# Turning half of the probabilities by VectorE's 32x32 squares and a trip through DRAM, in a two-layer cross-attention kernel

## The chip, the cores and the metric

The kernel runs on the 8 NeuronCores of one Trainium2 chip. 64 batches are shared out, 8 to a core, with no traffic between the cores. The metric is the device time of the slowest core in microseconds, lower is better.

## What is computed

Two layers, each of three parts on x (64 x 128 x 128), with a context of 64 x 77 x 96. All is float32. Cut to one part:

```python
def _attn(xq, xc, Wq, Wk, Wv, Wo, bo):          # 16 heads of 64
    q = (xq @ Wq).reshape(B, N, HEADS, D_HEAD)
    k = (xc @ Wk).reshape(B, S, HEADS, D_HEAD)
    v = (xc @ Wv).reshape(B, S, HEADS, D_HEAD)
    attn = softmax(einsum('bnhd,bshd->bhns', q, k) * D_HEAD ** -0.5)
    return einsum('bhns,bshd->bnhd', attn, v).reshape(B, N, HEADS * D_HEAD) @ Wo + bo

x = _attn(_ln(x, g1, b1), _ln(x, g1, b1), ...) + x     # self, 128 keys
x = _attn(_ln(x, g2, b2), context, ...) + x            # cross, 77 keys
x = _geglu_ff(_ln(x, g3, b3), Wp, bp, Wf, bf) + x      # 128 -> 2 x 512 -> 128
```

## The kernel before

Each core takes its 8 batches through the self phase, the cross phase and the feed-forward part of layer 0, then the same in layer 1. The unit of work in the attention is four heads of a batch, `q` = 0 to 3 within the batch and `k` counted through: 4 units a batch, 32 a phase, 64 a layer, 128 in all. Time is cut in steps `S`, one unit a step. Every engine has its own loop over all steps and does in step S its share of several units at once, each with a lag: scores and their maximum of unit S (TensorE `make_scores`, VectorE), exponentials, sums and reciprocals of unit S - 1 (`EXP_LAG`; ScalarE `exponentials`, VectorE), and on GpSimd the product of the two. In step S the probabilities of unit S - 3 (`T_LAG`) are turned by TensorE into the PSUM bank `tr_ps` (`turn_probs`, L640) and copied by ScalarE to `pt` (`copy_turned`, L785). Turning is needed because the second product sums over the keys, which have to lie on the partitions. When unit S - 4 (`PV_LAG`) is the last of its batch, `weigh_values` (L657) multiplies all 16 heads by the values, in two halves of 8 heads, into the two banks `ot_ps`; VectorE copies both to `ot` (L934). One step later `project` (L670) multiplies `ot` by the output weights into `y_ps`, which is the bank of half 0, and VectorE adds the result to x (`residual`).

So the four steps of a batch differ. I count them by S modulo 4: in step 3 the batch is weighed, in step 0 it is projected, steps 1 and 2 have the values of a coming batch. Around the units stand items, preparatory products with three banks `it_ps` in turn: "w" (products of weights and keys; ScalarE copies a high part `w_hi`, VectorE subtracts a low part `w_lo`, L821), "v" (values, copied by VectorE, L830), "x" (rows turned after the norm), "p" and "a" (weights, feed-forward). The class `Plan` puts each of them into a step by a table; within a step the order is scores, the first item, turning, weighing, projection, the other items, late items.

Each engine works in order. An instruction that waits for a semaphore holds up all that stands behind it on its engine. A head of `pt` turned by TensorE is kept in a ring of five units (`TRING`), the probabilities in a ring of four (`PRING`), scores in two banks. DMAs are issued by SyncE, which in the kernel before does nothing but load weights, context and x, and store the result.

Products of the attention's scores run as three passes over split float32 (`three`, L505 to L507); weighing, projection and turning run on plain float32.

Of the kernel before, what the change touches and what calls it, by code (L numbers as in the profile page):

```python
# [5 lines left out]
F32 = mybir.dt.float32  # L6
# [11 lines left out]
UPB = HEADS // HG  # L18
LAYERS = 2
# [4 lines left out]
VRING, PRING, TRING = 2, 4, 5  # L24
# [27 lines left out]
class Attention:  # L52

    def __init__(self, n, group, keys, kv_dim, heads_per_item):
        self.n, self.G, self.J, self.E, self.HI = n, group, keys, kv_dim, heads_per_item
        self.JP = keys + keys % 2
        self.GJ = group * self.JP
        self.groups = B // group
        self.w_items = HEADS // heads_per_item  # L60

# [8 lines left out]
class Plan:  # L70
# [13 lines left out]
    def __init__(self):  # L84
# [10 lines left out]
        for L in range(LAYERS):  # L95
# [12 lines left out]
            for g in range(1, SELF.groups):  # L108
# [6 lines left out]
                for s, count in enumerate((0, 0, 3, 1, 0, 2, 2, 0)):  # L115
# [100 lines left out]
def block_kernel(nc, x_in, ctx_in, wqk, wv, wo, bo, par, w1, w2, out):  # L216
# [20 lines left out]
    with ctx:  # L237
# [38 lines left out]
        pt = sb("pt", [P, TRING, HG * P])  # L276
# [43 lines left out]
        turned, pt_s = sem("turned"), sem("pt_s")  # L320

        pv, ot_s, y_half = sem("pv"), sem("ot_s"), sem("y_half")
# [17 lines left out]
        HI_NO = {it: i for i, it in enumerate(it for it in no if it[0] in "pw")}  # L340

# [16 lines left out]
        def resid_before(L, n, b):  # L358

            return residual_no(L, n, b) - B + 1  # L360

        @block.sync
        def _(sp):
# [29 lines left out]
            for L in range(LAYERS):  # L393

                sp.wait_ge(item_made, done("p", L, 0, 1, 1))
                load_raw(L, 1, 0)
                load_raw(L, 1, 1)

                splits_done(("wv", L, 0, 1))
                if L:  # L400
                    sp.wait_ge(ff_y, L * B)
                load_wv(L, 1)
                if L:

                    sp.wait_ge(y_half, 2 * att_batch(L, 0, 0))
                    load_wo(L, 1)

                sp.wait_ge(item_made, done("p", L, 1, 1, 1))
                sp.dma_start(raw_f, w1[L]).then_inc(f1_in, 16)
                if L + 1 < LAYERS:  # L410
                    splits_done(("wv", L, 1, 1))
                    load_wv(L + 1, 0)

                    sp.wait_ge(y_half, 2 * att_batch(L, 1, 0))
                    load_wo(L + 1, 0)

                    splits_done(("f1", L, 0, 1))
                    load_raw(L + 1, 0, 0)
                    load_raw(L + 1, 0, 1)
# [82 lines left out]
        def _(pe):  # L502
# [128 lines left out]
            def turn_probs(L, n, b, q, k):  # L631
                J = PHASES[n].J
                pe.wait_ge(probs_normed, k + 1)
                if L and n == 0 and b == 0 and q == 0:
                    pe.wait_ge(resid, residual_no(L - 1, 2, B - 1) + 1)
                if k:

                    pe.wait_ge(pt_s, k)
# [4 lines left out]
            def weigh_values(L, n, b, q, k):  # L643

                J, ab, R = PHASES[n].J, att_batch(L, n, b), residual_no(L, n, b)
                pe.wait_ge(pt_s, k + 1)
                pe.wait_ge(ot_s, 2 * ab)
# [6 lines left out]
                for half in range(2):  # L654
                    for h in range(half * HEADS // 2, (half + 1) * HEADS // 2):
                        u, t, col = k - UPB + 1 + h // HG, h % HG, h % (HEADS // 2) // 2 * P
                        ins = nc.tensor.matmul(ot_ps[half][DH * (h % 2):DH * (h % 2) + DH, col:col + P],  # L657
                                               v_sb[0:J, ab % VRING, h * DH:(h + 1) * DH],
                                               pt[0:J, u % TRING, t * P:(t + 1) * P], start=True, stop=True)
                    ins.then_inc(pv, 1)  # L660

            def project(L, n, b, q, k):
                ab = att_batch(L, n, b)
                if b == 0:
                    pe.wait_ge(wo_in, 16 * (2 * L + n + 1))
                for half in range(2):
                    pe.wait_ge(ot_s, 2 * ab + half + 1)
# [5 lines left out]
            def ff_project(L, b, chunks=range(FC)):  # L673
                if b == 0 and L == 0:
                    pe.wait_ge(f2_in, 16)
                if chunks[0] == 0 and (b >= FG or b % 2 == 0):

                    if b < FG:
                        pe.wait_ge(*((pt_s, (L + 1) * LAYER_UNITS) if b == 0 else (ot_s, (L + 1) * LAYER_UNITS // 2)))
# [16 lines left out]
            for S in STEPS:  # L696
# [7 lines left out]
                if unit:  # L704
                    turn_probs(*unit)
                unit = unit_at(S - PV_LAG)
                if unit and unit[3] == UPB - 1:
                    weigh_values(*unit)
# [24 lines left out]
        def _(act):  # L733
# [34 lines left out]
            def exponentials(L, n, b, q, k):  # L768
                ph = PHASES[n]
                act.wait_ge(nmax_s, k + 1)  # L770
                if k >= PRING:
                    act.wait_ge(turned, k - PRING + 1)
# [243 lines left out]
```

## Time and profile before

| | us |
|---|---|
| median of 3 runs | 452.55 (452.33 to 452.59) |
| the profiled execution's own time | 452.26 |
| its span, first to last instruction, slowest core | 450.5 |
| the other cores' spans | 449.2 to 450.2 |
| TensorE busy | 438.4 (97%) |
| ScalarE busy | 332.3 (74%) |
| VectorE busy | 320.3 (71%) |
| GpSimd busy | 171.4 (38%) |

### The profile page before, as it was taken

What the parts mean: (1) busy time and instruction counts of PE and PEld (TensorE: products, weight loads), DVE (VectorE), ACT (ScalarE), POOL (GpSimd) and SP (SyncE); (2) the same over time, 40 slices, a digit from 0 to 9 for tenths busy, and PEclk for the clock granted to TensorE, in tenths of its full rate; (3) what the DMA queues carried; (4) which work ended last, traced back from release to release, by engine and by line L of the source; (5) the groups of instructions that cost most, each with busy time, mean ns of one, the idle gap of its engine ahead of it and who ended that gap; (6) DMA issues with size and microseconds to landing.
All of it is one profiled execution on the core that took longest, in us unless ns stands there. A gap on an engine that the chain in (4) does not pass through costs nothing.

```text
span 450.5 us, 10660 instructions; the slowest of 8 cores (449.2 to 450.5 us)
## 1 busy us (share of the span) xinstructions
PE 438.4 (97%) x3702; PEld 392.4 (87%) x3702; DVE 320.3 (71%) x780; ACT 332.3 (74%) x1343; POOL 171.4 (38%) x220
## 2 busy tenths in 40 slices
PE   8999999999999999999999999999999999999997
PEld 8878898888998997888988889898899899888897
DVE  3979687687767666765779776768876776676564
ACT  2787888778888877875368978787888788676722
POOL 2445643432324553431222545333423334434320
PEclk9999999999999999999999999999999999999999
DMA  7910000003001002000022000000100000000001
GB/s 202 265 37 0 2 2 1 0 3 95 1 10 39 2 2 95 1 1 2 1 83 82 1 2 1 1 1 2 49 1 2 1 2 2 0 2 1 1 1 48
DMA packets 4661, 11.81 MB, mean 26 GB/s; under 512 B 1344, under 2 KB 1856, under 8 KB 4608
## 3 DMA queue, kind: packets, MB, share of 16 engines
q1 hardware_dynamic: 4608, 11.13, 8.2%
q8 instruction: 30, 0.49, 0.4%
q14 instruction: 23, 0.19, 0.1%
HBM read 10.61 MB, written 0.52 MB: 25 GB/s over the span
## 4 chain that ended last, share of the span: by engine, by line
PE 86%; DVE 5%; ACT 5%; issue 2%; POOL 1%; ACTq 0%; POOLq 0%; DVEq 0%
PE ot_ps L657 13%; PE ot_ps L670 12%; PE tr_ps L640 11%; PE it_ps L505 9%; PE it_ps L507 8%; PE it_ps L506 8%; PE sc_ps L505 7%; PE sc_ps L506 5%; PE sc_ps L507 5%; ACT probs L774 3%; PE tr_ps L685 2%; PE ot_ps L685 2%; PE it_ps L525 1%; PE it_ps L563 1%; DVE xn L891 1%
## 5 line engine op out<-in xcount | busy, mean ns | idle before, releaser
L492 POOL TENSOR_TENSOR probs<-probs,rrec 128x308 f32<-128x308 f32 (+1 forms) x128 | 111.7, 873 | 213.2 <-DVE rrec L926 213.0
L774 ACT ACTIVATE probs<-sc_ps,nmax 128x128 f32<-128x128 f32 (+1 forms) x512 | 171.4, 357 | 6.4 <-DVE nmax L902 6.1
L774 ACT ACTIVATION_READ_ACCUMULATOR probs<-sc_ps,nmax 128x1 f32 x512 | 110.3, 215 | 0.0
L785 ACT COPY pt<-tr_ps 77x512 f32<-77x512 f32 (+1 forms) x128 | 75.7, 591 | 40.8 <-PE tr_ps L640 40.4
L821 DVE TENSOR_TENSOR w_lo<-it_ps,w_hi 128x312 fp32r<-128x312 f32 (+1 forms) x128 | 73.5, 584 | 28.8 <-ACT w_hi L748 27.4
L748 ACT CAST w_hi<-it_ps 128x312 fp32r<-128x312 f32 (+1 forms) x128 | 64.2, 506 | 30.8 <-PE it_ps L507 27.8
L902 DVE TENSOR_REDUCE nmax<-sc_ps 128x4 f32<-128x308 f32 (+1 forms) x128 | 73.5, 575 | 7.3 <-PE sc_ps L507 6.0
L640 PE MATMUL tr_ps<-ident,probs 128*128 128x128 f32 (+1 forms) x512 | 77.3, 273 | 0.2
L640 PEld LDWEIGHTS tr_ps<-ident,probs 128*128 128x128 f32 (+1 forms) x512 | 62.8, 143 | 8.5 <-issue 1.0
L657 PE MATMUL ot_ps<-pt,v_sb 128*64 128x128 f32 (+1 forms) x1024 | 63.0, 276 | 0.0
L670 PE MATMUL ot_ps<-wo_sb,ot 128*128 128x128 f32 x512 | 62.4, 275 | 0.0
L657 PEld LDWEIGHTS ot_ps<-pt,v_sb 128*64 128x64 f32 (+1 forms) x1024 | 55.2, 137 | 5.7 <-issue 5.7
L670 PEld LDWEIGHTS ot_ps<-wo_sb,ot 128*128 128x128 f32 x512 | 59.7, 192 | 0.0
L505 PE MATMUL sc_ps<-w_hi,xt_hi 128*128 128x312 f32 (+1 forms) x128 | 52.2, 408 | 4.6 <-ACT probs L774 3.8
L934 DVE COPY ot<-ot_ps 128x512 f32<-128x512 f32 x64 | 42.9, 685 | 11.1 <-PE ot_ps L657 10.6
L830 DVE COPY v_sb<-it_ps 128x512 f32<-128x512 f32 (+1 forms) x64 | 43.4, 681 | 3.0 <-PE it_ps L507 1.6
L506 PE MATMUL sc_ps<-w_lo,xt_hi 128*128 128x312 f32 (+1 forms) x128 | 45.0, 352 | 0.0
L507 PE MATMUL sc_ps<-w_hi,xt_lo 128*128 128x312 f32 (+1 forms) x128 | 44.9, 351 | 0.0
L505 PE MATMUL it_ps<-xt_hi,a_hi 128*128 128x256 f32 x128 | 38.5, 301 | 2.0 <-DVE xt_lo L854 0.9
L507 PE MATMUL it_ps<-xt_hi,a_lo 128*128 128x256 f32 x128 | 36.1, 282 | 0.0
L506 PE MATMUL it_ps<-xt_lo,a_hi 128*128 128x256 f32 x128 | 36.0, 281 | 0.0
L505 PEld LDWEIGHTS sc_ps<-w_hi,xt_hi 128*128 128x128 f32 x128 | 24.1, 189 | 13.4 <-ACT probs L774 6.1
(96 smaller groups left out, 699.3 us busy)
## 6 DMA issues: line engine op xcount, KB each, us to landing
raw<-in_wqk SPq DMA_DIRECT2D x4, 512.0 KB, 5.4
wo_sb<-in_wo SPq DMA_DIRECT2D x4, 512.0 KB, 7.4
raw<-in_wqk SPq DMA_DIRECT2D x4, 448.0 KB, 7.8
hid<-in_wv SPq DMA_DIRECT2D x2, 512.0 KB, 6.7
raw<-in_w SPq DMA_DIRECT2D x2, 512.0 KB, 4.0
hid<-in_wv SPq DMA_DIRECT2D x2, 384.0 KB, 6.8
f_sb<-in_w SPq DMA_DIRECT2D x1, 512.0 KB, 12.3
bo_bc<-in_bo SPq DMA_DIRECT2D x1, 384.0 KB, 10.2
```

The source lines that it names most:

```text
L492: nc.gpsimd.tensor_tensor(pr, pr, rrec[:, k % PRING, :].unsqueeze(2).to_broadcast([P, HG, J]), ALU.mult).then_inc(probs_normed, 1)
L505: nc.tensor.matmul(out_, l_hi, r_hi, start=True, stop=False)
L506: nc.tensor.matmul(out_, l_hi, r_lo, start=False, stop=False)
L507: return nc.tensor.matmul(out_, l_lo, r_hi, start=False, stop=True)
L640: ins = nc.tensor.transpose(tr_ps[0:J, t * P:(t + 1) * P], probs[:, k % PRING, t, 0:J], ident[:])
L657: ins = nc.tensor.matmul(ot_ps[half][DH * (h % 2):DH * (h % 2) + DH, col:col + P], v_sb[0:J, ab % VRING, h * DH:(h + 1) * DH], pt[0:J, u % ...
L670: ins = nc.tensor.matmul(y_ps[:, 0:P], ot[:, half, ch, :], wo_sb[:, n, c, :], start=(c == 0), stop=(c == CHUNKS - 1))
L748: nc.scalar.copy(w_hi[:, w_slot(g), cols], src[:, 0:ph.HI * ph.GJ]).then_inc(item_hi_s, 1)
L774: ins = nc.scalar.activation(probs[:, k % PRING, t, 0:ph.J], sc_ps[k % 2][:, t * ph.JP:t * ph.JP + ph.J], ACT.Exp, bias=nmax[:, k % PRING, ...
L785: nc.scalar.copy(pt[0:J, k % TRING, :], tr_ps[0:J, :]).then_inc(pt_s, 1)
L821: nc.vector.tensor_tensor(w_lo[:, w_slot(g), cols], src[:, 0:ph.HI * ph.GJ], w_hi[:, w_slot(g), cols].bitcast(F32), ALU.subtract).then_inc ...
L902: nc.vector.tensor_reduce(nmax[:, k % PRING, :], sc_ps[k % 2][:, 0:HG * ph.JP].rearrange("p (h j) -> p h j", h=HG)[:, :, 0:ph.J], AX.X, AL ...
```

## The change

The first two units of each batch (q = 0 and 1, heads 0 to 7, which are half 0) are no longer turned by TensorE. VectorE transposes their probabilities in squares of 32x32 into `sq`. That turns each square but leaves it at its place on the partitions. When both units are done, SyncE stores `sq` to a scratch tensor in DRAM, `turns`, waits until it has landed, and loads it back as `pt_sq` with the squares at their right places, one DMA for each 32 keys: four in the self phase (512 KB stored, 512 KB loaded), three in the cross phase (384 KB and 320 KB). Two units of each batch (q = 2 and 3, half 1) go through TensorE and `pt` as before.

`weigh_values` stands last in its step on TensorE, takes half 1 first and waits for the loads (`moved`) ahead of half 0. The copy of half 0 from PSUM goes to ScalarE, at the end of its step; VectorE keeps half 1. `project` waits for half 0's copy, then for half 1's. The weight loads on SyncE are issued at fixed steps now, between the trips. The "w" items of the self phase are spread otherwise over the eight steps of two batches.

```diff
+BY_SQUARES = 2
+BY_PE = UPB - BY_SQUARES
...
-                for s, count in enumerate((0, 0, 3, 1, 0, 2, 2, 0)):
+                for s, count in enumerate((0, 0, 2, 1, 1, 1, 2, 1)):
...
+        def copy_weighed(engine, copy, ab, half):
+
+            engine.wait_ge(pv, 2 * ab + HALF_NO[half] + 1)
+            if ab:
+                engine.wait_ge(y_half, 2 * (ab - 1) + half + 1)
+            copy(ot[:, half, :, :], ot_ps[half][:].rearrange("p (c n) -> p c n", n=P)).then_inc(ot_s[half], 1)
+        HALF_NO = (1, 0)
...
+            def move_squares(L, n, b):
+
+                ab = att_batch(L, n, b)
+                sp.wait_ge(squares_turned, (ab + 1) * BY_SQUARES)
+                squares = PHASES[n].squares
+                if ab:
+                    sp.wait_ge(moved, moved_by(ab - 1))
+                sp.dma_start(turns[:, 0:squares], sq[:, 0:squares].rearrange("p j h c -> p j (h c)")).then_inc(stored, 16)
+                sp.wait_ge(stored, 16 * (ab + 1))
+                if ab:
+                    sp.wait_ge(pv, 2 * ab)
+                for j in range(squares):
+                    rows = min(SQUARE, (PHASES[n].J - j * SQUARE + 15) // 16 * 16)
+                    sp.dma_start(pt_sq[j * SQUARE:j * SQUARE + rows].rearrange("c i h x -> c i (h x)"),
+                                 turns[:, j].rearrange("(i c) x -> c i x", i=SQUARES)[0:rows]).then_inc(moved, 16)
...
+                unit = unit_at(S - T_LAG)
+                if unit and unit[3] == BY_SQUARES - 1:
+                    move_squares(*unit[:3])
...
-                for half in range(2):
+                for half in (1, 0):
+                    if half == 0:
+                        pe.wait_ge(moved, moved_by(ab))
                     for h in range(half * HEADS // 2, (half + 1) * HEADS // 2):
-                        u, t, col = k - UPB + 1 + h // HG, h % HG, h % (HEADS // 2) // 2 * P
+                        u, t, col = h // HG, h % HG, h % (HEADS // 2) // 2 * P
+                        turned_h = pt_sq[0:J, :, h, :] if u < BY_SQUARES else pt[0:J, u - BY_SQUARES, t * P:(t + 1) * P]
...
                 unit = unit_at(S - T_LAG)
-                if unit:
+                if unit and unit[3] >= BY_SQUARES:
                     turn_probs(*unit)
...
                 for it in plan.rest.get(S, ()):
                     item(it)
+                if weighed and weighed[3] == UPB - 1:
+                    weigh_values(*weighed)
...
+                if unit and unit[3] == UPB - 1:
+                    copy_weighed(act, nc.scalar.copy, att_batch(*unit[:3]), 0)
...
+            def turn_squares(L, n, b, q, k):
+
+                ab, squares = att_batch(L, n, b), PHASES[n].squares
+                dve.wait_ge(probs_normed, k + 1)
+                if q == 0 and ab:
+                    dve.wait_ge(stored, 16 * ab)
+                nc.vector.transpose(sq[:, 0:squares, HG * q:HG * (q + 1), :].rearrange("p j t c -> p t j c"),
+                                    probs[:, k % PRING, :, 0:squares * SQUARE].rearrange("p t (j c) -> p t j c", c=SQUARE)
+                                    ).then_inc(squares_turned, 1)
...
+                unit = unit_at(S - T_LAG)
+                if unit and 0 < unit[3] < BY_SQUARES:
+                    turn_squares(*unit)
                 unit = unit_at(S - PV_LAG)
                 if unit and unit[3] == UPB - 1:
...
+                    copy_weighed(dve, nc.vector.tensor_copy, att_batch(*unit[:3]), 1)
...
+                unit = unit_at(S - T_LAG)
+                if unit and unit[3] == 0:
+                    turn_squares(*unit)
```

Three places of the order, all in the late cross phase of layer 0, steps 3 and 0 of a batch. First TensorE, before: step 3 with its scores, four transposes, 16 heads weighed, then turned rows (an "x" item of the same step), step 0 with scores, four transposes and the beginning of the projection.

```order
L507 MATMUL sc_ps<-w_hi,xt_lo 128x312
L640 MATMUL tr_ps<-ident,probs 77x128 [waits pt_s,probs_normed]
L640 MATMUL tr_ps<-ident,probs 77x128 x3
L657 MATMUL ot_ps<-pt,v_sb 64x128 [waits resid,item_out,ot_s,pt_s]
L657 MATMUL ot_ps<-pt,v_sb 64x128 x15
L563 MATMUL it_ps<-ident,xn 128x128 [waits normed_rows,item_out]
...
L507 MATMUL sc_ps<-w_hi,xt_lo 128x312
L640 MATMUL tr_ps<-ident,probs 77x128 [waits pt_s,probs_normed]
L640 MATMUL tr_ps<-ident,probs 77x128 x3
L670 MATMUL ot_ps<-wo_sb,ot 128x128 [waits ot_s]
```

The same stretch of TensorE now.

```order
L557 MATMUL sc_ps<-w_hi,xt_lo 128x312
L711 MATMUL ot_ps<-pt,v_sb 64x128 [waits resid,ot_s1,item_out,ot_s0,pt_s]
L711 MATMUL ot_ps<-pt,v_sb 64x128 x7
L711 MATMUL ot_ps<-pt_sq,v_sb 64x128 [waits moved]
L711 MATMUL ot_ps<-pt_sq,v_sb 64x128 x7
L613 MATMUL it_ps<-ident,xn 128x128 [waits normed_rows,item_out]
...
L557 MATMUL sc_ps<-w_hi,xt_lo 128x312
L725 MATMUL ot_ps<-wo_sb,ot 128x128 [waits ot_s0]
```

Eight transposes are gone from the two steps, and the second half of the weighing waits for the loads. Second ScalarE, before: exponentials and copies of turned units in turn.

```order
L774 ACTIVATE probs,rsum<-sc_ps,nmax 128x77 [waits turned,nmax_s]
L774 ACTIVATE probs,rsum<-sc_ps,nmax 128x77 x3
L785 COPY pt<-tr_ps 77x512 [waits pv,turned]
L774 ACTIVATE probs,rsum<-sc_ps,nmax 128x77 [waits turned,nmax_s]
L774 ACTIVATE probs,rsum<-sc_ps,nmax 128x77 x3
```

ScalarE now, where the first two rows are the exponentials of step 3 and the rows behind the copy `ot<-ot_ps` those of step 0, which belong to the unit scored in step 3.

```order
L830 ACTIVATE probs,rsum<-sc_ps,nmax 128x77 [waits turned,nmax_s]
L830 ACTIVATE probs,rsum<-sc_ps,nmax 128x77 x3
L389 COPY ot<-ot_ps 128x512 [waits y_half,pv]
L830 ACTIVATE probs,rsum<-sc_ps,nmax 128x77 [waits turned,nmax_s]
L830 ACTIVATE probs,rsum<-sc_ps,nmax 128x77 x3
L830 ACTIVATE probs,rsum<-sc_ps,nmax 128x77 [waits squares_turned,nmax_s]
```

The copy of the weighed half 0 stands ahead of the exponentials of the next step. Third VectorE, before, steps 3 and 0.

```order
L902 TENSOR_REDUCE nmax<-sc_ps 128x4 [waits scores]
L926 RECIPROCAL rrec<-rsum 128x4 [waits exps]
L934 COPY ot<-ot_ps 128x512 [waits y_half,pv] x2
L902 TENSOR_REDUCE nmax<-sc_ps 128x4 [waits scores]
L926 RECIPROCAL rrec<-rsum 128x4 [waits exps]
L863 TENSOR_TENSOR x<-x,ot_ps 128x128 [waits x_biased,y_half]
```

VectorE now, the same steps.

```order
L972 TENSOR_REDUCE nmax<-sc_ps 128x4 [waits scores]
L996 RECIPROCAL rrec<-rsum 128x4 [waits exps]
L389 COPY ot<-ot_ps 128x512 [waits y_half,pv]
L950 STREAM_TRANSPOSE sq<-probs 128x4x3x32 [waits stored,probs_normed]
L972 TENSOR_REDUCE nmax<-sc_ps 128x4 [waits scores]
L996 RECIPROCAL rrec<-rsum 128x4 [waits exps]
L950 STREAM_TRANSPOSE sq<-probs 128x4x3x32 [waits probs_normed]
L923 TENSOR_TENSOR x<-x,ot_ps 128x128 [waits x_biased,y_half]
```

One of the two copies is gone; q = 0 is turned at the end of step 3, q = 1 in step 0 behind the maximum of the new scores and the reciprocal.

## Rows read from the trace of the kernel before

**Rows 1.** The page: busy time by engine, and the chain's shares by line
```profile
PE 438.4 (97%) x3702; PEld 392.4 (87%) x3702; DVE 320.3 (71%) x780; ACT 332.3 (74%) x1343; POOL 171.4 (38%) x220
...
PE ot_ps L657 13%; PE ot_ps L670 12%; PE tr_ps L640 11%; PE it_ps L505 9%; PE it_ps L507 8%; PE it_ps L506 8%; PE sc_ps L505 7%; PE sc_ps L506 5%; PE sc_ps L507 5%; ACT probs L774 3%; PE tr_ps L685 2%; PE ot_ps L685 2%; PE it_ps L525 1%; PE it_ps L563 1%; DVE xn L891 1%
```

**Rows 2.** The chain that ended last, in order of time: start us, us, what (weighings)
```profile
50.60 1.90 PE ot_ps L657 x32
...
63.23 1.90 PE ot_ps L657 x32
...
76.50 1.90 PE ot_ps L657 x32
...
118.03 1.90 PE ot_ps L657 x32
...
128.98 1.90 PE ot_ps L657 x32
...
140.49 1.90 PE ot_ps L657 x32
...
151.87 1.90 PE ot_ps L657 x32
...
162.36 1.90 PE ot_ps L657 x32
...
171.80 1.90 PE ot_ps L657 x32
...
181.22 1.90 PE ot_ps L657 x32
...
191.05 1.90 PE ot_ps L657 x32
...
200.46 1.90 PE ot_ps L657 x32
...
211.44 1.90 PE ot_ps L657 x32
```

**Rows 3.** The timeline about a weighing in the cross phase: start, duration in us
```profile
172.10 0.61 ACT L785 COPY pt<-tr_ps 77x512 f32<-77x512 f32 x1
...
172.57 0.36 ACT L774 ACTIVATE probs<-sc_ps,nmax 128x77 f32<-128x77 f32 x1
...
173.63 0.41 PE L505 MATMUL sc_ps<-w_hi,xt_hi 128*128 128x312 f32 x1
173.69 0.24 ACT L774 ACTIVATION_READ_ACCUMULATOR probs<-sc_ps,nmax 128x1 f32 x1
...
174.17 0.60 PE L640 MATMUL tr_ps<-ident,probs 128*77 128x128 f32 x4
...
174.61 1.95 PE L670 MATMUL ot_ps<-wo_sb,ot 128*128 128x128 f32 x16
```

**Rows 4.** The page's costliest groups: the copy of a weighed half
```profile
L934 DVE COPY ot<-ot_ps 128x512 f32<-128x512 f32 x64 | 42.9, 685 | 11.1 <-PE ot_ps L657 10.6
```

**Rows 5.** The timeline in the self phase: two heads of a "w" item
```profile
73.76 0.29 PE L505 MATMUL it_ps<-xt_hi,a_hi 128*128 128x256 f32 x1
...
74.12 0.28 PE L505 MATMUL it_ps<-xt_hi,a_hi 128*128 128x256 f32 x1
```

**Rows 6.** DMA issues, median us from issue to landing
```profile
raw<-in_w SPq DMA_DIRECT2D x2, 512.0 KB, 4.0
...
x<-in_x SPq DMA_DIRECT2D x2, 128.0 KB, 5.0
...
out_y<-x SPq DMA_DIRECT2D x1, 256.0 KB, 2.0
out_y<-x SPq DMA_DIRECT2D x2, 128.0 KB, 1.9
```

**Rows 7.** The timeline of SyncE's issues at the start
```profile
0.72 0.39 SPq L372 DMA_DIRECT2D x<-in_x  x1
1.16 0.42 SPq L366 DMA_DIRECT2D raw<-in_wqk  x1
```

More of the change, by code:

```diff
@@ L23 @@
 PS_BANK = 512
-VRING, PRING, TRING = 2, 4, 5
+VRING, PRING = 2, 4
+SQUARE, SQUARES = 32, 4
 IBANKS = 3
@@ L60, in __init__ @@
         self.w_items = HEADS // heads_per_item
+        self.squares = -(-keys // SQUARE)
 SELF = Attention(0, 2, P, P, 2)
@@ L319, in block_kernel @@
         scores, nmax_s, exps, recips, probs_normed = sem("scores"), sem("nmax_s"), sem("exps"), sem("recips"), sem("probs_normed")
-        turned, pt_s = sem("turned"), sem("pt_s")
-        pv, ot_s, y_half = sem("pv"), sem("ot_s"), sem("y_half")
+        turned, pt_s, squares_turned, stored, moved = sem("turned"), sem("pt_s"), sem("squares_turned"), sem("stored"), sem("moved")
+        pv, y_half = sem("pv"), sem("y_half")
+        ot_s = [sem(f"ot_s{i}") for i in range(2)]
         gate, gelu, ff_y = sem("gate"), sem("gelu"), sem("ff_y")
@@ L340, in block_kernel, with turned_by_pe, wait_probs_free, moved_by @@
         HI_NO = {it: i for i, it in enumerate(it for it in no if it[0] in "pw")}
+        def turned_by_pe(k):
+            return k // UPB * BY_PE + max(0, k % UPB + 1 - BY_SQUARES)
+        def wait_probs_free(engine, k):
+            if k % UPB < BY_SQUARES:
+                engine.wait_ge(squares_turned, k // UPB * BY_SQUARES + k % UPB + 1)
+            else:
+                engine.wait_ge(turned, turned_by_pe(k))
+        def moved_by(ab):
+            return 16 * sum(PHASES[bb // B % 2].squares for bb in range(ab + 1))
         def ff_y_ps(b):
@@ L645, in weigh_values @@
                 J, ab, R = PHASES[n].J, att_batch(L, n, b), residual_no(L, n, b)
-                pe.wait_ge(pt_s, k + 1)
-                pe.wait_ge(ot_s, 2 * ab)
+                pe.wait_ge(pt_s, turned_by_pe(k))
+                for half in range(2):
+                    pe.wait_ge(ot_s[half], ab)
                 if R:
@@ L703, in _ @@
                 unit = unit_at(S - T_LAG)
-                if unit:
+                if unit and unit[3] >= BY_SQUARES:
                     turn_probs(*unit)
                 unit = unit_at(S - PV_LAG)
-                if unit and unit[3] == UPB - 1:
-                    weigh_values(*unit)
+                weighed = unit
                 unit = unit_at(S - Y_LAG)
@@ L771, in exponentials @@
                 if k >= PRING:
-                    act.wait_ge(turned, k - PRING + 1)
+                    wait_probs_free(act, k - PRING)
                 for t in range(HG):
@@ L780, in copy_turned @@
                 J = PHASES[n].J
-                act.wait_ge(turned, k + 1)
-                if k >= TRING:
-                    act.wait_ge(pv, (k - TRING) // 2 + 1)
-                nc.scalar.copy(pt[0:J, k % TRING, :], tr_ps[0:J, :]).then_inc(pt_s, 1)
+                act.wait_ge(turned, turned_by_pe(k))
+                if k >= UPB:
+                    act.wait_ge(pv, 2 * att_batch(L, n, b))
+                nc.scalar.copy(pt[0:J, q - BY_SQUARES, :], tr_ps[0:J, :]).then_inc(pt_s, 1)
             for S in STEPS:
@@ L797, in _ @@
                 unit = unit_at(S - T_LAG)
-                if unit:
+                if unit and unit[3] >= BY_SQUARES:
                     copy_turned(*unit)
-                for it in plan.late.get(S - 1, []) + plan.rest.get(S, []):
+                unit = unit_at(S - PV_LAG)
+                late = plan.late.get(S - 1, []) + plan.rest.get(S, [])
+                for it in late:
                     item_hi(it)
+                if unit and unit[3] == UPB - 1:
+                    copy_weighed(act, nc.scalar.copy, att_batch(*unit[:3]), 0)
         @block.vector
```

79 lines of the change are left out of this document (42 added, 37 removed).

## The prediction

> **What bounds the kernel now.** I read the page first. TensorE is busy 97% of the span and its lines make up nearly the whole of the chain that ended last; the transposes of the probabilities alone (L640) are 11% of it [rows 1]. VectorE (71%) and ScalarE (74%) have room, and the DMA queues are nearly idle after the start. So time taken off TensorE's list is time gained, as long as nobody makes TensorE wait for something else. Then I read the chain in order of time and picked one row a batch, the one that weighs the values (L657). The distance from row to row is the period of a batch: in the self phase 12.63 and 13.27 us in turn (50.60, 63.23, 76.50), 10.95 for its last batch (118.03 to 128.98), in the cross phase 11.51, 11.38, 10.49, 9.44, 9.42, 9.83, 9.41 and 10.98 [rows 2]. The reader is to see that the cross batches get short, because the preparatory products run out there. Last I read the timeline of one short cross batch, for what each engine does about the weighing [rows 3].
>
> **Removed.** Per batch 8 of 16 transposes. Four start at 174.17 and the next work of TensorE at 174.61 (L670); the chain has such a group at 11% of the span over 128 units, which is 0.38 us each, the timeline 0.44 [rows 1, 3]. I take 0.44: 0.88 us a batch, 28 us over the 32 batches of both layers, if nothing else comes last. That is the floor, about 424 us. ScalarE loses two copies of 0.47 us (start to start, 172.10 to 172.57) and gets one back from VectorE [rows 3]; VectorE loses one copy of 0.685 us [rows 4] and gets two transposes of 32x32 squares. No row shows that operation; 128x512 elements should cost at least what the copy of as many costs without PSUM's share, 0.5 us, and at most twice the copy. I take 0.65 us for a self unit and 0.5 for a cross one. Both engines keep room: VectorE's balance is +0.6 us a batch of over 9.
>
> **Moved.** In the self phase one weight item goes from the third step of the even batches to the odd ones. Three of its six matmuls take 0.36 us (73.76 to 74.12), the item 0.72 [rows 5]. Over two batches it cancels; singly TensorE's need becomes 13.27 - 0.88 - 0.72 = 11.7 and 12.63 - 0.88 + 0.72 = 12.5 us.
>
> **Added, and where I expect the stall.** The squares of q=1 are turned in the step after the weighing of the batch ahead, and half 0 of their own batch cannot be weighed before they have been to DRAM and back. This closes a loop from the end of one weighing (0) to the end of the next, and in-order queues make it long. (1) ScalarE now copies half 0 at the end of the step, and the exponentials of that step's unit stand behind it. In the kernel before they started while TensorE was still weighing (172.57 against the next scores at 173.63) [rows 3]. Now: 0.15 to wake, 0.47 for the copy, 1.36 for four exponentials (172.57 to the end of the read at 173.93): 1.98. (2) VectorE's reciprocal waits for these, and the turning of q=1 stands behind the reciprocal: 0.27 with its waking (an estimate, since it has four elements a partition) and 0.5, so 2.75. In the self phase the exponentials and the turning run over 128 keys in place of 77; I add 0.1 and 0.15, which gives 3.0. (3) The store. Rows: 256 KB lands in 2.0 us, 128 KB in 1.9, loads of 512 KB in 4.0 with nothing else under way [rows 6]. The cross store is 384 KB: at least 2.2, at most 4.0, I take 3.0; the self store of 512 KB at least 2.4, at most 4.0, I take 3.5. (4) The loads. SyncE issues them 0.44 to 0.47 us apart (0.72, 1.16) [rows 7], so the last of three starts 0.93 after the first and the last of four 1.4. Each is 64 or 128 KB: at least 1.9, at most the 5.0 us that such loads took in the crowd of the start [rows 6]; the queue is otherwise empty here, so I take 2.2. With 0.1 for each of two wakings of SyncE the round trip is 6.33 us in the cross phase (5.2 to 10) and 7.3 in the self phase (5.9 to 10.6). (5) 0.1 to wake TensorE and half a weighing, 0.95 of 1.90 [rows 2].
> The loop is 2.75 + 6.33 + 0.1 + 0.95 = 10.15 us in the cross phase and 3.0 + 7.3 + 0.1 + 0.95 = 11.35 in the self phase.
>
> The trip's price could also be had from the Trainium skill, "DMA: Bandwidth & Descriptors", Measured under Bandwidth: its rule asks for transfers of 1 MiB or more, and calls those under 64 KB bound by descriptors. The pieces here are far under it; the busy time it lists for 64 KB, 0.95 us, lies below the landing times of [rows 6], so by it I would estimate no more than the sum has.
>
> **Sum.** A batch takes the longer of TensorE's need and the loop. Cross phase, need = period before less 0.88: 10.63, 10.50, and then the loop of 10.15 in place of 9.61, 8.56, 8.54, 8.95, 8.53 and 10.10. Against before this gives +0.88, +0.88, +0.34, -0.71, -0.73, -0.32, -0.74, +0.83: together 0.4 us gained. Most of what the removal gives there goes into waiting. Self phase: 11.7 and 12.5 are over 11.35, but in the odd batches a low part of an item stands ahead of the reciprocal (about a copy and a subtraction, 1.0 us), so 12.35 is nearly as long: three pairs gain 1.76 each, 5.3; the last batch goes from 10.95 to 11.35, -0.4; the first gains about 0.4, since its start is bound by the loads. Together 5.3. A layer gains 5.7, both 11.5 us. Against the profiled execution's own 452.26 us that is 440.8; its time is 0.3 under the median of 452.55, which is nothing here. TensorE will wait 1.2 to 1.6 us in each of the short cross batches.
>
> Hidden at no cost: the weight loads on the same queue (two of 512 KB at most between two trips; each is issued when its own wait is over, about a step ahead of the next store, and would cost 2 us once a layer if it met one); the projection's wait for ScalarE's copy (0.62 us after the weighing, under scores of 0.54 and in the loop's shade); the DRAM traffic as such, 28 MB in some 440 us or 64 GB/s, half of what one store of 256 KB in 2.0 us moves [rows 6].
>
> **Rivals.**
> A, the trip is shorter than I think (5.2 us cross, 5.9 self). For it: stores of 256 KB need hardly more than of 128 KB [rows 6]. Then the cross loop is 9.0, the losses of the short batches turn into gains of about 0.4, the layer gains 12 and the time is about 428; with no loop at all 424.
> B, slower: the trip is longer. Each 0.1 us costs about 0.8 in a layer's cross phase and, past 0.1 more, 0.6 in its self phase. The break-even is a trip 0.5 us above mine (6.8 and 7.8); at 0.7 above, cross batches of 10.85 lose 4.3 us a layer and self ones gain 1.7: 457.5; at 1.2 above about 470. For it: the crowd's 5.0 us, the 1 KB pieces that no row has alone, and eight cores that do it at once. Against it: the rest of the queue is empty. The mechanism is the same in-order loop, and it decides from 10.65 us a cross batch.
> A rule of the Trainium skill bears on B ("DMA: Bandwidth & Descriptors", Latency and other measured facts): an access to HBM takes 0.2 us on average and up to 2 us at high load, and the receipt of the write is most of a DMA's fixed time. The trip has two such receipts one after the other. No row here shows a store with all cores in step; by that rule the time would lie on B's side.
> C, ScalarE's blocked copy costs by itself: scores of the step after next need the delayed exponentials at 2.0 us, and TensorE reaches them after the projection, which starts once the copy is there (about 0.7) and takes 1.7 (12% of the span over 32 batches [rows 1]): 2.4. That is 0.4 us of room. If it is gone, each batch loses up to 0.5 us, 16 us in all where the loop does not cover it already: about 448. It is within the forecast's range.
> D, no change: the same sums that happen to cancel.
>
> **Chances.** Forecast, a gain of 5 to 17 us (435 to 447): 0.42. A: 0.2. C or a slightly longer trip, 447 to 451.6: 0.08. Within 0.2% (0.9 us, about what a measurement of this kernel can tell): 0.04. B, slower: 0.26. The range leaves out A below 431 and B above 457: 431 to 457. Faster 0.70, same 0.04, slower 0.26.
>
> **What would show it.** TensorE's weighing split in two, with a wait for the load of the turned squares ahead of half 0, longest in the late cross batches and absent from the even self ones; cross batches all near 10.2 us; ScalarE's exponentials behind the copy; VectorE's turning 2.2 to 2.4 us after the weighing's end; store to landing 3.0 to 3.5. I am wrong if TensorE waits nowhere for a load (A), if it waits in every self batch (B), or if it waits for ScalarE's exponentials (C).

## The result, and the profile after: slower by 4%

The changed kernel takes 470.51 us (median of 4 runs, 468.09 to 472.50) against 452.57 for the kernel before beside it. The ratio is 1.040 with an interval of 1.034 to 1.045. The forecast's sum was 440.8 in a range of 431 to 457. It was wrong, and in its sign.
The page of the changed kernel (span 466.2 us) has these rows for busy time and for the chain that ended last; they answer to [rows 1].

```profile
PE 428.2 (92%) x3446; PEld 374.8 (80%) x3446; DVE 332.6 (71%) x812; ACT 315.4 (68%) x1311; POOL 171.3 (37%) x220
...
PE 41%; DMA 29%; ACT 9%; DVE 9%; issue 6%; SPq 5%; POOL 1%; ACTq 0%; DVEq 0%; POOLq 0%
DMA pt_sq<-turns 17%; DMA turns<-sq 12%; PE ot_ps L711 10%; ACT probs L830 6%; PE ot_ps L725 6%; SPq L436 5%; PE it_ps L555 4%; DVE sq L950 4%; PE it_ps L557 3%; PE it_ps L556 3%; PE sc_ps L555 3%; PE sc_ps L556 2%; PE sc_ps L557 2%; PE tr_ps L740 2%; PE ot_ps L740 2%
```

TensorE did shed work (438.4 to 428.2 us busy, some of it at the lower clock), but it is busy 92% of a longer span in place of 97%, and the chain now runs through the two transfers of the trip and SyncE's issues for a third of the time. The rows of who waited for whom (us in total, times, the longest) have the trip on both of TensorE's engines, its weight load and its matmul; it is the same wait seen twice, some 22 times in 32 batches:

```profile
ACT ot L389 <- PE ot_ps L711: 68.1, 32, 5.0
...
PEld ot_ps L711 <- DMA pt_sq<-turns: 29.4, 22, 3.1
...
PE ot_ps L711 <- DMA pt_sq<-turns: 24.0, 21, 2.8
```

The chain in order of time shows the loop itself, here one turn of it in the self phase, each row with its start and duration in us:

```profile
56.61 2.61 DMA turns<-sq
...
60.53 4.43 DMA pt_sq<-turns
65.01 1.12 PE ot_ps L711 x16
...
67.24 0.56 ACT probs L830 x4
67.92 0.23 ACT probs L830
68.18 0.18 DVE rrec L996
68.36 0.61 DVE sq L950
68.99 2.62 DMA turns<-sq
...
72.93 4.63 DMA pt_sq<-turns
77.60 1.09 PE ot_ps L711 x16
```

Store, three issues of SyncE, the last load, half 0 weighed, exponentials, reciprocal, turning, store: every link is the forecast's, in its order. From the end of half 0 (66.13) to the store is 2.86 us, where the forecast had 3.0. From the store to half 0 is 8.40 and 8.61 us, where it had 7.3.

The median landings tell which part of the trip is longer:

```profile
pt_sq<-turns SPq DMA_DIRECT2D x96, 128.0 KB, 2.9
turns<-sq SPq DMA_DIRECT2D x16, 512.0 KB, 2.7
turns<-sq SPq DMA_DIRECT2D x16, 384.0 KB, 2.4
```

The stores are cheaper than I took them (3.5 and 3.0). The loads are not: 2.9 in the median over all of a trip's loads, 2.5 at least. The last load of a trip alone counts. On this core it takes 3.0 to 5.0 us where there are four (median 3.9), and 2.5 to 5.0 where there are three (median 2.8).

The trips differ much among themselves. From the issue of the store to the landing of the last load they take, over all eight cores, 7.0 to 10.7 us in the self phase (mean 8.1) and 5.8 to 8.7 in the cross phase (mean 6.6). Counted in the same way, without SyncE's waking ahead of the store, the forecast had 7.2 and 6.23 for every one. The traces show what the long ones have in common: other transfers under way on the same 16 DMA engines. The page counts 28 transfers that load instructions, 16 KB each (queue q8), and there are smaller ones on q14. This is the store issued at 82.64, seen in the window 82.6 to 87.1:

```profile
q1 hardware_dynamic: 144, 0.52, 30.0%
q8 instruction: 1, 0.02, 1.3%
...
turns<-sq SPq DMA_DIRECT2D x1, 512.0 KB, 4.5
```

The one issued at 68.99 had no such company and landed in 2.6. Of the 256 stores of the eight cores, 170 had no transfer of instructions (8 KB or more) or weights beside them, and they landed in 2.3 to 3.0 us; the other 86 took up to 5.0. Whole trips without such company took 7.4 us in the self phase (median of 36, 7.0 to 9.0) and 6.0 in the cross phase (median of 22, 5.8 to 6.4). Those beside instructions alone took 8.3 and 6.65 in the median, and eight in the cross phase beside weight loads alone took 7.65. So only 58 of 256 trips ran alone, and these cost about what the forecast gave to all. No run took the instruction transfers away, so this is a reading of the traces and not an experiment.

The cross phase, in the timeline about one of its waits:

```profile
198.38 1.98 PE L711 MATMUL ot_ps<-pt_sq,v_sb 77*64 77x128 f32 x16 [2.68 <-DMA pt_sq<-turns]
...
200.41 0.59 ACT L389 COPY ot<-ot_ps 128x512 f32<-128x512 f32 x1 [4.79 <-PE ot_ps L711]
...
202.36 0.55 DVE L950 STREAM_TRANSPOSE sq<-probs 128x384 f32<-128x384 f32 x1
...
202.93 0.34 SPq L430 DMA_DIRECT2D turns<-sq  x1
```

TensorE stood still for 2.68 us, and the 16 records that follow take 1.98 us where others of this run take 1.09 to 1.12 for the same work. That is the lower level of the clock, 1.2 GHz. The busy time by stretches (span, then PE, PEld, DVE, ACT, POOL, clock, DMA share, GB/s) has it for the short cross batches and not for the first ones:

```profile
130.00:165.00 35.00, 32.99 (x286) 28.90 (x287) 25.30 (x69) 25.88 (x121) 16.27 (x21) 1.00 0.24 78
165.00:206.00 41.00, 34.37 (x252) 29.77 (x251) 22.34 (x61) 23.00 (x123) 13.32 (x18) 0.83 0.26 89
```

By phase, with the start of half 0 counted, as it is what the loop sets:

| | before | now | forecast |
|---|---|---|---|
| layer 0, self, second batch to last | 78.4 | 79.1 (51.56 to 130.67) | 4.9 less |
| layer 0, to the last cross batch | 82.5 | 92.0 (to 222.67) | 0.4 less |
| layer 1, self, second batch to last | 78.3 | 78.9 (278.44 to 357.31) | 4.9 less |
| layer 1, to the last cross batch | 82.5 | 86.7 (to 443.97) | 0.4 less |

The self phases gained nothing, and the cross phases lost 14 of the 16 us by which this core's span grew. The forecast had TensorE wait in the cross phase above all and not in the even self batches. It waits for a load in 12 of the 16 self batches and in 10 of the 16 cross batches.

### The profile page after: what moved, and what is told of

Same layout as the page of the kernel before. It is cut to its first block, busy times and chain, and to the rows that moved or that the text cites. A ratio compares the mean times of both kernels' runs of the same rounds, so it can differ in the third digit from the quotient of the medians.

```text
span 466.2 us, 10261 instructions; the slowest of 8 cores (454.2 to 466.2 us)
## 1 busy us (share of the span) xinstructions
PE 428.2 (92%) x3446; PEld 374.8 (80%) x3446; DVE 332.6 (71%) x812; ACT 315.4 (68%) x1311; POOL 171.3 (37%) x220
## 4 chain that ended last, share of the span: by engine, by line
PE 41%; DMA 29%; ACT 9%; DVE 9%; issue 6%; SPq 5%; POOL 1%; ACTq 0%; DVEq 0%; POOLq 0%
DMA pt_sq<-turns 17%; DMA turns<-sq 12%; PE ot_ps L711 10%; ACT probs L830 6%; PE ot_ps L725 6%; SPq L436 5%; PE it_ps L555 4%; DVE sq L950 4%; PE it_ps L557 3%; PE it_ps L556 3%; PE sc_ps L555 3%; PE sc_ps L556 2%; PE sc_ps L557 2%; PE tr_ps L740 2%; PE ot_ps L740 2%
## 5 line engine op out<-in xcount | busy, mean ns | idle before, releaser
L830 ACT ACTIVATION_READ_ACCUMULATOR probs<-sc_ps,nmax 128x1 f32 x512 | 112.3, 219 | 0.0
L725 PE MATMUL ot_ps<-wo_sb,ot 128*128 128x128 f32 x512 | 68.8, 292 | 0.8
L725 PEld LDWEIGHTS ot_ps<-wo_sb,ot 128*128 128x128 f32 x512 | 65.5, 206 | 4.9 <-ACT ot L389 3.3
L389 ACT COPY ot<-ot_ps 128x512 f32<-128x512 f32 x32 | 18.8, 587 | 68.1 <-PE ot_ps L711 68.1
L711 PE MATMUL ot_ps<-pt_sq,v_sb 128*64 128x128 f32 (+1 forms) x512 | 37.7, 293 | 24.1 <-DMA pt_sq<-turns 24.0
L555 PE MATMUL sc_ps<-w_hi,xt_hi 128*128 128x312 f32 (+1 forms) x128 | 53.3, 416 | 4.5 <-ACT probs L830 3.7
L711 PEld LDWEIGHTS ot_ps<-pt_sq,v_sb 128*64 128x64 f32 (+1 forms) x512 | 30.2, 146 | 29.5 <-DMA pt_sq<-turns 29.4
L841 ACT COPY pt<-tr_ps 128x512 f32<-128x512 f32 (+1 forms) x64 | 37.7, 590 | 20.9 <-PE tr_ps L690 20.5
L950 DVE STREAM_TRANSPOSE sq<-probs 128x512 f32<-128x512 f32 (+1 forms) x64 | 39.9, 624 | 0.0
L690 PE MATMUL tr_ps<-ident,probs 128*128 128x128 f32 (+1 forms) x256 | 38.5, 272 | 0.0
```

What stands on the lines that cost most here:

```text
L555: nc.tensor.matmul(out_, l_hi, r_hi, start=True, stop=False)
L725: ins = nc.tensor.matmul(y_ps[:, 0:P], ot[:, half, ch, :], wo_sb[:, n, c, :], start=(c == 0), stop=(c == CHUNKS - 1))
L830: ins = nc.scalar.activation(probs[:, k % PRING, t, 0:ph.J], sc_ps[k % 2][:, t * ph.JP:t * ph.JP + ph.J], ACT.Exp, bias=nmax[:, k % PRING, ...
L950: nc.vector.transpose(sq[:, 0:squares, HG * q:HG * (q + 1), :].rearrange("p j t c -> p t j c"), probs[:, k % PRING, :, 0:squares * SQUARE] ...
```

## The experiments

All ratios are to the kernel before on the same chip; below 1 is faster.

**The order without the trip.** `BY_SQUARES = 0`, a ring of five for `pt` again, no squares, no DMAs; the weighing last, half 1 first, the copy of half 0 on ScalarE and the new steps of the items stay.

```diff
-BY_SQUARES = 2
+BY_SQUARES = 0
+TRING = 5
```

> Order alone, without the trip: all four units of a batch are turned by TensorE again, but the weighing still stands last in its step, half 1 first, ScalarE copies half 0 and the weight items keep their new steps. Loop theory (the loss is the latency of the DRAM trip inside an in-order loop): the order costs little, 452 to 456 us, granted clock 1.000. Rival, order theory (ScalarE's blocked exponentials and the late weighing are the loss): 462 us or more.

451.03 us, ratio 0.998 (0.997 to 0.999), clock 1.000, a little under the 452 to 456 expected. The order is a hair better than the old one. Neither the late weighing nor ScalarE's copy costs anything while nothing is waited for behind them.

**The trip made, its result not read.**

```diff
-                    if half == 0:
-                        pe.wait_ge(moved, moved_by(ab))
...
-                        turned_h = pt_sq[0:J, :, h, :] if u < BY_SQUARES else pt[0:J, u - BY_SQUARES, t * P:(t + 1) * P]
+                        turned_h = pt[0:J, u % 2, t * P:(t + 1) * P]
```

> The whole trip is made, with all its DMAs, squares and waits on SyncE and VectorE, but half 0 is weighed with the turned units of half 1 and waits for no load, so the result of half 0 is left out. Loop theory: only the latency is taken off TensorE's path, so the kernel runs at TensorE's need, 425 to 432 us, clock 1.000. Rival, load theory (28 MB more traffic and two more transposes a batch on VectorE slow everything): 440 us or more.

430.32 us, ratio 0.952 (0.951 to 0.953), clock 1.000 on all cores. So 28 MB of traffic, the transposes on VectorE and SyncE's work do not keep the kernel from a gain of 22 us. What the changed kernel takes beyond this, 40 us, is the latency that TensorE waits for, with what follows from the waiting. The run also prices the removal: against the order alone, on the same chip, the transposes taken off TensorE are worth 21 us, where I had 28.

**ScalarE's copy behind the next exponentials.** `copy_weighed` for half 0 moves from the end of its step to the place behind `exponentials` of the next.

```diff
+                unit = unit_at(S - PV_LAG - 1)
+                if unit and unit[3] == UPB - 1:
+                    copy_weighed(act, nc.scalar.copy, att_batch(*unit[:3]), 0)
```

> One edit on the changed kernel: ScalarE copies half 0 behind the exponentials of the next step instead of ahead of them, so these run during the weighing. Loop theory: the loop is shorter by the copy and most of the exponentials, bounded by the maximum that VectorE still has to take first, some 0.9 us a batch; the trip waits shrink and the time falls by 15 to 25 us, to 445 to 455. Rival (the exponentials are off the path, or the projection's later start takes all back): 466 to 472.

453.90 us, ratio 1.005 (1.003 to 1.007). One instruction at another place takes back 16 of the 18 us without a change of the trip. The same copy cost nothing in the run without the trip. Its time is worth what stands behind it on the loop: TensorE's two rows of waiting for the loads fall from 29.4 and 24.0 us to

```profile
PEld ot_ps L711 <- DMA pt_sq<-turns: 16.9, 15, 2.9
...
PE ot_ps L711 <- DMA pt_sq<-turns: 13.2, 12, 2.6
```

**The store made twice.** A second store of the same data behind the first.

```diff
-                sp.wait_ge(stored, 16 * (ab + 1))
+                sp.wait_ge(stored, 32 * ab + 16)
+                sp.dma_start(turns[:, 0:squares], sq[:, 0:squares].rearrange("p j h c -> p j (h c)")).then_inc(stored, 16)
+                sp.wait_ge(stored, 32 * (ab + 1))
```

> The changed kernel with the store made twice, one behind the other, which adds 2.3 to 2.7 us to every trip and changes nothing else. Loop theory: nearly every one of 32 batches is bound by the loop, so 28 to 32 times 2.5 us, 535 to 550 us, plus what the clock loses more. Rival (only the short cross batches are bound, as forecast): 14 times 2.5 and a part of it in the self phase, 500 to 520.

560.50 us, ratio 1.234 (1.226 to 1.242). By the ratios that is 88 us more than the changed kernel for 32 stores of 2.3 to 2.7 us, 2.75 each. TensorE now waits for the loads in all 32 batches, and the price is that of all 32, so the changed kernel stands on the steep side of the loop already, in the self phase too. The total was above the 535 to 550 expected; the granted clock was 0.88 to 0.91, which is likely to hold the rest.

**One load a trip, two loads a trip.** In both, all loads are made for the first batch alone.

```diff
-                for j in range(squares):
+                for j in range(squares if ab == 0 else 1):
```

> The changed kernel with only the first 32 keys loaded back after the first batch: one load of 128 KB a trip, so three quarters of the moved squares are left out. Queueing theory: it lands in about 2.5 us, the trip is some 5.2 us, under every batch's need, and the kernel runs near TensorE's need, 430 to 440 us. Piece theory (a load in 1 KB pieces takes 4 us by itself): trip 6.7, 443 to 455 us.

> The same with two loads a trip, half of the moved squares in the self phase left out. Queueing theory: about half way, the second load starts 0.42 us later and lands in 2.7 to 3.2; trip about 6, 438 to 450 us. Piece theory: only the 0.42 us more than with one load.

438.89 us, ratio 0.971 (0.966 to 0.976), as expected, and 450.87, ratio 0.996 (0.993 to 0.999), just above the range. With one load a trip the landing is

```profile
pt_sq<-turns SPq DMA_DIRECT2D x35, 128.0 KB, 2.4
```

That is the forecast's price (2.2) within 0.2. A load of 128 KB in pieces of 1 KB is not slow by itself. With two the median is 2.7, with three and four 2.9. Where neither instructions nor weights are under way, the last load lands, in the median over all cores, in 2.5 us if it is alone, 2.8 if it is the last of two or of three, and 3.5 if it is the last of four: loads issued 0.42 us apart lengthen each other. Fewer loads are also fewer bytes, so these two runs do not tell whether number or bytes do it.

The two runs say more than the price of a load, if the mean trips are set beside the times (from the store's issue to the last landing, all cores, from the second batch on):

| | self | cross | time, us |
|---|---|---|---|
| changed kernel | 8.1 | 6.6 | 470.5 |
| loads in whole rows (the next run) | 7.6 | 6.2 | 457.0 |
| two loads a trip | 6.3 | 6.1 | 450.9 |
| one load a trip | 5.5 | 5.3 | 438.9 |
| the forecast | 7.2 | 6.23 | 440.8 |
| its rival A | 5.8 | 5.1 | 428 |

With trips shorter than the forecast's the kernel still takes 10 us more than the forecast, and at rival A's size 11 more. So the length of the mean trip explains some 20 of the 30 us by which the forecast was off, and about 10 lie elsewhere in the sum.

**The same loads in whole rows of 4 KB.** Count, partitions and bytes stay; the permutation is left out.

```diff
-                    sp.dma_start(pt_sq[j * SQUARE:j * SQUARE + rows].rearrange("c i h x -> c i (h x)"),
-                                 turns[:, j].rearrange("(i c) x -> c i x", i=SQUARES)[0:rows]).then_inc(moved, 16)
+                    sp.dma_start(pt_sq[j * SQUARE:j * SQUARE + rows].rearrange("c i h x -> c (i h x)"),
+                                 turns[j * SQUARE:j * SQUARE + rows].rearrange("c i x -> c (i x)")).then_inc(moved, 16)
```

> The changed kernel with the same number of loads, each in whole rows of 4 KB: the squares come back unpermuted, so the permutation is left out and half 0 is weighed with wrong places. Piece theory (the loads are slow because of 1 KB pieces): the last load lands 1.5 us or more sooner, 445 to 455 us. Count theory (three or four transfers one behind the other, each on 32 partitions): no difference, 466 to 474.

457.02 us, ratio 1.011 (1.008 to 1.014), about 13 us better than the changed kernel. The median landing is 2.6 in place of 2.9, the longest 4.3 in place of 5.0 (profiled cores). So the small pieces are a part of the price when several loads are under way. The time lies between the two ranges. Of my two theories neither holds alone; I had expected 1.5 us at the last landing, and the mean trip is 0.4 to 0.5 us shorter.

**Other layouts of the trip.** In the first the store permutes and one load brings whole rows; in the second each load fills all partitions.

```diff
-                sp.dma_start(turns[:, 0:squares], ...)
+                for j in range(squares):
+                    sp.dma_start(turns[j * SQUARE:(j + 1) * SQUARE].rearrange("c i x -> i c x"), sq[:, j].rearrange("p h c -> p (h c)")).then_inc(stored, 16)
```

> The changed kernel with the permutation on the store's side: three or four stores in pieces of 1 KB, then one load in whole rows of 4 KB. The result is the same. If four transfers in 1 KB pieces cost what they do in either direction, the trip stays as long: 462 to 474 us. If it is reads from DRAM in small pieces that are slow, 452 to 460.

```diff
+                for i in range(SQUARES):
+                    sp.dma_start(pt_sq[0:squares * SQUARE, i].rearrange("p h x -> p (h x)"),
+                                 turns[i * SQUARE:(i + 1) * SQUARE, 0:squares].rearrange("c j x -> j c x")).then_inc(moved, 16)
```

> The changed kernel with four loads each of which fills all partitions with one piece of 1 KB a partition (by source square row) instead of 32 partitions with four pieces. The result is the same; the cross phase has four loads in place of three. If 32 partitions a transfer are what makes the loads slow, 450 to 460 us; if not, 466 to 475, the cross phase a little longer for the fourth load.

581.87 us (ratio 1.289) and 604.42 (1.334). Both expectations failed by over 100 us, and neither run says anything about the direction or the partitions, because something else changed with them. In the second, a stretch of the four loads in the self phase and one in the cross phase read

```profile
67.50:74.70 7.20, 4.03 (x36) 3.40 (x34) 6.04 (x15) 3.45 (x12) 2.98 (x4) 1.00 0.23 73
...
229.80:235.80 6.00, 1.73 (x19) 1.30 (x19) 2.78 (x9) 1.82 (x11) 2.19 (x3) 1.00 0.17 60
```

and in the first, the stretch of four stores

```profile
64.70:70.80 6.10, 5.98 (x49) 5.16 (x47) 5.11 (x14) 5.34 (x21) 3.26 (x5) 1.00 0.25 83
```

The last figures but one are the DMA share: 0.23, 0.17 and 0.25 through 6 to 7 us in which transfers were under way, where stretches of the changed kernel's loads have 0.32 (194.60 to 198.30) to 0.60 (60.50 to 64.90). The Trainium skill has a rule for it ("DMA: Bandwidth & Descriptors", Why a DMA increments its semaphore by 16 and not by 1): a transfer is spread over the largest number of engines up to 16 that divides the outermost dimension of both sides. The outermost dimension of the second run's patterns is 4 in the self and 3 in the cross phase, that of the first run's stores 4. With 4 or 3 of the 16 engines the share could not pass 0.25 or 0.19. The three rows, 0.23, 0.17 and 0.25, agree with it.

**Filling the wait.** Extra matmuls into the free bank ahead of the wait for the loads: 8 in the self and 20 in the cross phase, then 0 and 8.

```diff
+                        for i in range(FILL[n]):
+                            nc.tensor.matmul(ot_ps[0][:, 0:P], ident_r[:], ident_r[:], start=True, stop=True)
```

> One edit on the changed kernel: TensorE does 8 (self) or 20 (cross) extra matmuls of 128 columns into the free half-0 bank ahead of its wait for the loads. They add work that nothing reads. Clock theory (the fallen granted clock after each wait is most of the loss): clock 1.000 and 458 us or less. Loop theory (latency first, the clock second): clock near 1.000, time 461 to 468, since only the half-speed stretches come back.

> The changed kernel with 8 extra matmuls of 128 columns (about 1 us, read by nothing) ahead of TensorE's wait for the loads, in the cross phase alone, where the waits are 2 to 3 us. The first filler (8 and 20) kept the clock but overran the waits, so it could not price the clock. If the fallen clock costs what its share of the span says (some 24 us at the lower level, so up to 12 us lost), the clock is 0.99 or more and the time 458 to 466. If the clock is only a symptom, the time stays at 467 to 473.

498.15 us (ratio 1.101, 1.100 to 1.103) with the clock at 0.99 to 1.00, and 474.44 (1.047, 1.043 to 1.051) with the clock at 0.975 to 1.000. Both times lie above all the ranges expected. The large filler keeps the clock nearly whole and loses 28 us. It takes 2.4 us in each cross batch, and TensorE's weight load then waits for the loads of the trip in only 7 batches:

```profile
PEld ot_ps L714 <- DMA pt_sq<-turns: 7.1, 7, 1.5
```

So this kernel is bound for the most part by TensorE's lengthened work, and the run cannot price the clock. The small one raised the clock only in part (the changed kernel has 0.960 to 0.989) and is no faster than the changed kernel (1.034 to 1.045). What the clock costs is therefore not isolated.

Rows give an estimate. On the profiled core 4 of the 32 weighings of half 0 stand at or near the lower level: those at 175.50, 198.38 and 443.97 take 1.97 or 1.98 us, that at 419.57 takes 1.56. They pay 0.9 or 0.5 each. Behind the first two the projection took 3.07 and 3.41 us in place of 1.78, and the next half 0 started 0.6 and 1.2 us after its loads had landed. Behind the last no load is waited for, and the rest of TensorE's slowed work, some 2.3 us, is on the path. Together about 7 us on this core. The waits ahead of the four were 2.83, 2.68, 1.88 and 1.70 us; after two others, of 1.94 and 1.95, the matmuls ran at full speed (1.09).

**The squares a step earlier.** They need only the normalised probabilities, which are there after two steps.

```diff
+SQ_LAG = 2
...
-                unit = unit_at(S - T_LAG)
+                unit = unit_at(S - SQ_LAG)
                 if unit and unit[3] == BY_SQUARES - 1:
                     move_squares(*unit[:3])
```

and the same for `turn_squares` on VectorE.

> The changed kernel with its squares turned one step earlier (a lag of 2 steps in place of 3 for q = 0 and 1, on VectorE and on SyncE), nothing else. The store then starts before the weighing of the batch ahead; only the loads still wait for it. Loop theory: store, copy, exponentials, reciprocal and turning leave the loop, what is left of it is load (4 to 6 us) plus half a weighing, shorter than any batch; the time is that of the unread trip, 430 to 436 us, clock 1.000. Rival: another wait takes the place (VectorE held up by the probabilities that are not yet normalised, or loads still late in the cross phase), 440 to 460 us.

433.15 us, ratio 0.957 (0.955 to 0.959). This beats both kernels. TensorE waits for a load at the very first weighing and at one other, and nowhere else on the profiled core. What is left against the unread trip (430.32) has one visible cause, in the chain of this kernel:

```profile
164.34 6.50 DMA turns<-sq
```

a store behind two weight loads of 512 KB that SyncE had issued at 160.56: 6.5 us in place of 2.4.

**Both mends together.**

> Both mends: squares a step earlier, and ScalarE's copy of half 0 behind the next exponentials. Loop theory: with the store out of the loop the exponentials no longer lie on it, so the second mend brings nothing more, 431 to 434 us, and may cost a little since the projection starts later. Rival: the two add up, 425 to 430.

442.86 us, ratio 0.978 (0.974 to 0.981), 10 us worse than the earlier squares alone, where little or nothing was expected. With the loop open the exponentials wait for nobody, and TensorE's projection waits for ScalarE's copy:

```profile
PEld ot_ps L726 <- ACT ot L390: 15.3, 18, 1.5
...
PE ot_ps L726 <- ACT ot L390: 12.1, 17, 1.3
```

With the earlier squares alone the first of these waits was 4.2 us in all. The edit that gave 16 us in one kernel takes 10 in the other.

## Why the prediction was wrong

- **What bounds the kernel**: right. With the trip's result unread the kernel speeds up by 22 us and TensorE is the limit again. **What is removed** was sized too high: four transposes taken as 0.44 us from the timeline, 28 us in all, where the runs show 21. The floor is 430.3 and not 424.
- **That the in-order queues close a loop, and through which instructions**: right, link by link in the chain. ScalarE's copy was rightly put on it (16 us for its place alone), and the order by itself rightly costed at nothing.
- **From the weighing's end to the store**: 3.0 us against 2.86, and 2.75 against some 2.6 in the cross phase (200.36 to 202.93). The squares cost 0.69 (128x512) and 0.56 us (128x384) against 0.65 and 0.5. Odd self batches have the item ahead of the reciprocal, as forecast: 3.93 us (52.68 to 56.61).
- **The step that failed: term (4), the price of the last load, and with it one size for every trip.** I took 2.2 us for each load because "the queue is otherwise empty here". It is not. It holds the trip's own loads: a lone one lands in 2.4 to 2.5, the last of three in 2.8 and the last of four in 3.5, all without other company. And the same 16 DMA engines carry instructions and weights beside most trips, with which the last load takes up to 5.5 us and a store up to 5.0. Alone, the stores gave back what the loads took, 2.65 and 2.3 against 3.5 and 3.0, so that an undisturbed trip came out about right (7.4 and 6.0 us in the median against 7.2 and 6.23), by luck, as two errors cancelled. The mean trip is 8.1 and 6.6.
- **The sum** stood on a kink, and this was in the text: break-even at 0.5 us more, "at 1.2 above about 470". The trips are longer by 0.9 (self) and 0.4 (cross) in the mean. By the forecast's own slopes that is some 457 us, an estimate. Rival B, which had 0.26, is what happened in direction and mechanism; its price for such a trip was too low. The run with two loads shows the same from the other side: about 10 us over the forecast with trips no longer than the forecast's.
- **What these 10 us are** is not isolated. Three things are missing from the sum or too small in it: TensorE's need (the 6 us of the floor); the spread of the trips, since a batch takes the longer of need and loop, so that a long trip costs and a short one does not give back as much; and the clock, which fell after waits of 1.7 to 2.8 us and for which I had no term (about 7 us on the profiled core in the changed kernel).
- **Rival B's rule** from the Trainium skill ("DMA: Bandwidth & Descriptors", Latency and other measured facts: an access to HBM takes up to 2 us at high load) is neither needed nor excluded. The stores do not show it: with all eight cores running they landed in 2.65 and 2.3 us when nothing else was under way. For the loads it stays open, since the run with one load a trip took away most of the bytes together with the company. The other rule that the forecast took from the Trainium skill ("DMA: Bandwidth & Descriptors", Bandwidth), that transfers under 64 KB are bound by descriptors, is about whole transfers; those of this trip have 64 to 512 KB, and only their pieces are small.
- **"Hidden at no cost: the weight loads"**: only partly. The last load issued at 170.50, with two weight loads issued behind it at 170.97, took 4.96 us. In the run with one load a trip the lone load at that place took 4.85. In the kernel with earlier squares a store behind them took 6.5.
- **Rival A** did not happen, **rival C** neither by itself, as the run of the order shows.

## What to carry to other kernels

Where a result leaves an engine's path and comes back through a DMA, write down the whole loop from one wait to the next, with everything that stands ahead of its instructions on each in-order engine, and compare it with the shortest period, not the mean. Price the last transfer of a group by a group, and ask what else the DMA engines carry meanwhile, the loading of instructions included. Do not give one size to a wait that comes 32 times: look at its spread. A step of lag taken where the data are ready early was worth 37 us here. A microsecond more on the trip cost 34 (the doubled store), a microsecond less gave back 16 to 28 (the table of trips).

## What was not expected of the hardware

- Loads of 128 KB issued 0.42 us apart, with nothing else under way: the last lands in 2.5 us if it is alone, 2.8 with two or three, 3.5 with four (medians).
- A store of 512 KB to DRAM lands in 2.65 us and one of 384 KB in 2.3 when alone; loads of 512 KB took 4.0 [rows 6]. None of 170 such stores took over 3.0 us. With instructions or weights being loaded beside it, a store took up to 5.0.
- Matmuls after some TensorE waits of 1.7 to 2.8 us ran at half speed, 1.98 us for 16 records in place of 1.09 to 1.12, and after others of 1.9 us they did not. Keeping it busy through such waits kept the clock at 0.99 to 1.00, at a cost of 28 us.
- Two layouts whose outermost dimension is 4 or 3 had a DMA share of 0.17 to 0.25 where the changed kernel's loads have 0.32 to 0.60, and cost 111 and 134 us.
